# Cross-attention on one core: the third head's maximum ahead of a tile's end in some units, and another order of loads, splits and stack reads at the start

## The edit

In units with sums or a mask block, VectorE takes the third head's maximum before it finishes the tile, and in others after it, as before. The bias of an O tile is added ahead of both. Ahead of the loop, VectorE fills two rows of k_stack first and then splits Wk, scales and splits Wq; the Wv split is two units earlier. The sync engine's stores of the split weights and the reads of the first K and Q stacks are issued in earlier units. ScalarE makes one small copy first, and TensorE writes the four exponential banks from the first weight tile, 16 matmuls in place of 4.

```diff
@@ sync
+            load_raw(0, 1, NK - 1)
             load_weight(WvT, probs[:, 2], wv_loaded)
             load_weight(WoT, wo[:, :, :], wo_loaded)
...
-            load_raw(0, 1, NK - 1)
...
             for y in range(START, END):
-                if PLAN.stack_group(y) is not None:
+                if y == -13:
+                    scratch(0, (ctxT[:, 0:NG], q_stack[:, 2 * HG:3 * HG].bitcast(FP32)), wk_split,
+                            wk_scratch)
+                if y == -10:
+                    scratch(1, (total[:, :, :], rows[:, :, :]), wq_split, wq_scratch)
+                if y == -9:
+                    stack("K", 0)
+                if PLAN.stack_group(y):
                     stack("K", PLAN.stack_group(y))
                     stack("Q", PLAN.stack_group(y))
                 if PLAN.max_group(y) is not None:
                     move_maxes(PLAN.max_group(y))
-                if y == -10:
-                    scratch(0, (ctxT[:, 0:NG], k_stack[:, 2 * HG:3 * HG].bitcast(FP32)), wk_split,
-                            wk_scratch)
+                tile = PLAN.tile(y + 2)
+                if y < -7 and tile and tile[0] in "QK":
+                    load_weights(tile)
                 tile = PLAN.tile(y - 1)
                 if tile and tile[0] in "QK":
                     keep_halves(tile)
                 if y == -9:
-                    scratch(1, (total[:, :, :], rows[:, :, :]), wq_split, wq_scratch)
...
+                    stack("Q", 0)
...
@@ scalar
             act.wait_ge(consts_made, 5)
+            nc.scalar.copy(warm[:, :], eps_t[:, :]).then_inc(table_loaded, 1)
@@ vector
+            nc.vector.memset(k_stack[3 * D:3 * D + 2, :, :].bitcast(FP32),
+                             -1.0).then_inc(minus_ones, 1)
             dve.wait_ge(wk_loaded, FULL)
             first_tile(0, wk_raw[:, :, 0])
+            split(wk_raw, by_tile(ctxT[:, 0:NG]), by_tile(q_stack[:, 2 * HG:3 * HG]), wk_split)
...
             first_tile(1, wq_raw[:, :, 0])
...
-            split(wk_raw, by_tile(ctxT[:, 0:NG]), by_tile(k_stack[:, 2 * HG:3 * HG]), wk_split)
+            dve.wait_ge(consts_made, 7)
+            split(wq_raw, by_tile(total[:, :, :]), by_tile(rows[:, :, :]), wq_split)
 
             def prologue(y):
-                if y == -8:
-                    dve.wait_ge(consts_made, 7)
-                    split(wq_raw, by_tile(total[:, :, :]), by_tile(rows[:, :, :]), wq_split)
-                if y == -7:
+                if y == -9:
                     dve.wait_ge(wv_loaded, FULL)
                     split(probs[:, 2], wv_hi[:, :, :], wv_lo[:, :, :], wv_split)
+                if y == -8:
...
-                if y == -4:
-                    dve.wait_ge(wk_scratch, 2 * FULL)
-                    nc.vector.memset(k_stack[3 * D:3 * D + 2, :, :].bitcast(FP32),
-                                     -1.0).then_inc(minus_ones, 1)
...
+                ring_wanted = PLAN.sums(y) or PLAN.mask(y)
+                if tile and tile[0] == "O":
+                    bias_output(tile)
+                if ring_wanted:
+                    row_max(y, 2)
                 if tile:
                     finish_tile(tile)
-                row_max(y, 2)
+                if not ring_wanted:
+                    row_max(y, 2)
                 row_max(y, 3)
@@ tensor
+            pe.wait_ge(first_hi, 1)
+            for b in range(4 * HG):
+                mm = nc.tensor.matmul(exp_banks[:, b % HG], w_tile[:, 0, 0, 0],
+                                      w_tile[:, 0, 0].rearrange("p t c -> p (t c)"),
+                                      start=True, stop=True)
+            mm.then_inc(banks_written, 1)
+
             def prologue(y):
-                if y == -6:
-                    pe.wait_ge(wv_split, 2)
-                    for b in range(HG):
-                        mm = nc.tensor.matmul(exp_banks[:, b], wv_hi[:, 0, 0:P], wv_hi[:, 0],
-                                              start=True, stop=True)
-                    mm.then_inc(banks_written, 1)
```

More of the change, by code:

```diff
@@ L167, in xattn_program @@
         shift = sb("shift", [P, NC])
-        masked_t = sb("masked_t", [P, 1])
+        masked_t, warm = sb("masked_t", [P, 1]), sb("warm", [P, 1])
         eps_t, half_t = sb("eps_t", [P, 1]), sb("half_t", [P, 1])
@@ L185, in xattn_program @@
         wk_split, wq_split, wv_split = sem("wk_split"), sem("wq_split"), sem("wv_split")
-        banks_written = sem("banks_written")
+        banks_written, table_loaded = sem("banks_written"), sem("table_loaded")
         bv_wide = sem("bv_wide")
@@ L349, in _ @@
                 if y == -9:
-                    scratch(1, (total[:, :, :], rows[:, :, :]), wq_split, wq_scratch)
[L351 to L357, removed]
+                    stack("Q", 0)
+                tile = PLAN.tile(y + 2)
+                if y >= -7 and tile and tile[0] in "QK":
+                    load_weights(tile)
+                tile = PLAN.tile(y + 4)
+                if tile and tile[0] == "O":
+                    load_row(tile)
                 seq, at = y // UPS + 1, y % UPS
@@ L606, in by_tile @@
                 return t.rearrange("p n (t c) -> p t n c", t=NK).bitcast(FP32R)
+            nc.vector.memset(k_stack[3 * D:3 * D + 2, :, :].bitcast(FP32),
+                             -1.0).then_inc(minus_ones, 1)
             dve.wait_ge(wk_loaded, FULL)
             first_tile(0, wk_raw[:, :, 0])
+            split(wk_raw, by_tile(ctxT[:, 0:NG]), by_tile(q_stack[:, 2 * HG:3 * HG]), wk_split)
+            dve.wait_ge(qk_bias_loaded, 2 * FULL)
+            nc.vector.tensor_scalar(bq_s[:, :], bq_s[:, :], SCALE, None,
+                                    ALU.mult).then_inc(bq_scaled, 1)
             dve.wait_ge(wq_loaded, FULL)
@@ L614, in _ @@
             first_tile(1, wq_raw[:, :, 0])
-            dve.wait_ge(qk_bias_loaded, 2 * FULL)
-            nc.vector.tensor_scalar(bq_s[:, :], bq_s[:, :], SCALE, None,
-                                    ALU.mult).then_inc(bq_scaled, 1)
-            split(wk_raw, by_tile(ctxT[:, 0:NG]), by_tile(k_stack[:, 2 * HG:3 * HG]), wk_split)
+            dve.wait_ge(consts_made, 7)
+            split(wq_raw, by_tile(total[:, :, :]), by_tile(rows[:, :, :]), wq_split)
             def prologue(y):
-                if y == -8:
-                    dve.wait_ge(consts_made, 7)
-                    split(wq_raw, by_tile(total[:, :, :]), by_tile(rows[:, :, :]), wq_split)
-                if y == -7:
+                if y == -9:
                     dve.wait_ge(wv_loaded, FULL)
                     split(probs[:, 2], wv_hi[:, :, :], wv_lo[:, :, :], wv_split)
+                if y == -8:
                     dve.wait_ge(consts_loaded, 4 * FULL)
@@ L660, in turn_max, with bias_output @@
                     "p a h c -> p (a h c)").bitcast(FP32)).then_inc(max_turned, 1)
+            def bias_output(tile):
+                m = PLAN.o[tile]
+                dve.wait_ge(proj_done, PLAN.no[tile] + 1)
+                nc.vector.tensor_tensor(proj_bank[:, 0], proj_bank[:, 0], bo_all[:, :],
+                                        ALU.add).then_inc(o_biased, 1)
             def finish_tile(tile):
@@ L665, in finish_tile @@
                     m = PLAN.o[tile]
-                    dve.wait_ge(proj_done, PLAN.no[tile] + 1)
-                    nc.vector.tensor_tensor(proj_bank[:, 0], proj_bank[:, 0], bo_all[:, :],
-                                            ALU.add).then_inc(o_biased, 1)
                     dve.wait_ge(o_biased, m + 1)
```

## What the kernel has to compute

```python
Q = split_heads(x @ Wq.T + bq)
K = split_heads(ctx @ Wk.T + bk)
V = split_heads(ctx @ Wv.T + bv)
scores = einsum('bhqd,bhkd->bhqk', Q, K) / sqrt(32)
scores = where(mask[:, None] == 0, -1e9, scores)
c = einsum('bhqk,bhkd->bhqd', softmax(scores), V)   # heads joined again
y = c @ Wo.T + bo + x
out = (y - mean(y)) / sqrt(var(y) + 1e-5) * ln_g + ln_b
```

## Baseline

| | before |
|---|---|
| time, median of 3 runs | 1756.46 us (1754.41 to 1756.84) |
| time of the profiled execution | 1753.16 us |
| its span | 1751.4 us |
| PE busy | 1652.2 us (94%) |
| ACT busy | 1342.4 us (77%) |
| POOL busy | 1284.4 us (73%) |
| DVE busy | 1155.7 us (66%) |
| chain that ended last | PE 81%, DVE 7%, issue 4%, ACT 3% |
| mean granted TensorE clock | 0.982 |

### Its profile

How to read it: one execution, slowest core, us unless ns; L and a number is a source line. 1 busy time by engine, 2 the same in 40 slices (tenths; PEclk the granted TensorE clock), 3 DMA queues, 4 the chain that set the end, 5 groups by cost and what they waited for, 6 DMA issues and landing times.

```text
span 1751.4 us, 24771 instructions
## 1 busy us (share of the span) xinstructions
PE 1652.2 (94%) x7716; PEld 977.5 (56%) x7716; DVE 1155.7 (66%) x2835; ACT 1342.4 (77%) x1537; POOL 1284.4 (73%) x835
## 2 busy tenths in 40 slices
PE   3689999999999999999999999999999999999987
PEld 2456656565665656566565555656555565656532
DVE  4465676666667676666767667676766767676653
ACT  2078788887877878787787878778787878878774
POOL 3056577877877887787887787788778769778765
PEclk8799999999999999999999999999999999999998
DMA  9667577576766757766775866677586666656501
GB/s 335 181 170 215 156 208 197 185 201 196 207 184 198 210 171 206 205 194 179 203 213 161 226 193 198 174 215 206 156 231 188 197 187 202 206 156 193 165 19 66
DMA packets 181058, 330.65 MB, mean 189 GB/s; under 512 B 37440, under 2 KB 37440, under 8 KB 180928
## 3 DMA queue, kind: packets, MB, share of 16 engines
q1 hardware_dynamic: 180928, 329.08, 64.9%
HBM read 239.87 MB, written 89.13 MB: 188 GB/s over the span
## 4 chain that ended last, share of the span: by engine, by line
PE 81%; DVE 7%; issue 4%; ACT 3%; DMA 2%; POOL 2%; SPq 0%; DVEq 0%; POOLq 0%; ACTq 0%
PE proj_bank L913 43%; PE ring L811 11%; PE exp_banks L826 11%; PE ctx_bank L842 10%; PE ring L862 3%; DVE ring L650 3%; ACT qk_hi L550 2%; POOL total L422 1%; PE ring L871 1%; DVE proj_bank L667 1%; DMA stack_scratch<-qk_lo 1%; PE exp_banks L949 1%; DVE qk_lo L675 1%; POOL total L430 1%; DMA q_stack<-stack_scratch 0%
## 5 line engine op out<-in xcount | busy, mean ns | idle before, releaser
L650 DVE CUSTOM_DVE_ANT_0 ring<-ring,bias 128x512 f32<-128x512 f32 x1024 | 687.3, 712 | 320.7 <-PE ring L811 320.6
L530 ACT ACTIVATE probs<-exp_banks 128x1024 f32<-128x1024 f32 x512 | 523.7, 1023 | 282.1 <-PE exp_banks L826 282.0
L504 ACT CAST exp_banks<-biasT 128x1024 f32<-128x1024 bf16 x512 | 520.7, 1017 | 23.7 <-ACT probs L530 0.7
L826 PE MATMUL exp_banks<-q_stack,k_stack 98*128 98x512 f32 x1024 | 373.6, 447 | 5.4 <-ACT exp_banks L504 5.3
L811 PE MATMUL ring<-k_stack,q_stack 96*128 96x512 f32 x1024 | 331.6, 403 | 11.8 <-DVE maxes L650 8.3
L430 POOL TENSOR_TENSOR total<-total,probs 128x1024 f32<-128x1024 f32 x126 | 297.3, 2380 | 9.3 <-POOL total L422 0.4
L422 POOL TENSOR_TENSOR total<-total,probs 128x2048 f32<-128x2048 f32 x63 | 289.8, 4600 | 9.6 <-ACT probs L530 3.2
L422 POOL TENSOR_TENSOR total<-probs 128x2048 f32<-128x2048 f32 x63 | 290.4, 4609 | 0.1
L437 POOL CAST max_parts<-maxes 128x16 fp32r<-128x16 f32 x64 | 12.6, 196 | 370.5 <-DVE maxes L650 370.5
L842 PE MATMUL ctx_bank<-probs,v 128*32 128x512 f32 x2048 | 275.3, 610 | 0.7 <-DVE ctxT L708 0.7
L826 PEld LDWEIGHTS exp_banks<-q_stack,k_stack 98*128 98x128 f32 x1024 | 194.0, 191 | 110.0 <-issue 68.1
(11 more groups left out here) (77 smaller groups left out, 1861.0 us busy)
## 6 DMA issues: line engine op xcount, KB each, us to landing
w_tile<-w_scratch SPq DMA_DIRECT2D x126, 512.0 KB, 4.4
k_stack<-stack_scratch SPq DMA_DIRECT2D x192, 256.0 KB, 5.3
q_stack<-stack_scratch SPq DMA_DIRECT2D x192, 256.0 KB, 7.0
stack_scratch<-qk_hi SPq DMA_DIRECT2D x128, 256.0 KB, 2.1
stack_scratch<-qk_lo SPq DMA_DIRECT2D x128, 256.0 KB, 2.5
raw<-cT_dram SPq DMA_DIRECT2D x64, 256.0 KB, 4.9
raw<-xT_dram SPq DMA_DIRECT2D x64, 256.0 KB, 4.6
raw<-mask_dram SPq DMA_DIRECT2D x64, 256.0 KB, 4.4
```

What stands on the lines that cost most here:

```text
L504: nc.scalar.copy(exp_banks[:, 2 - 2 * wave:4 - 2 * wave, :], biasT[:, kc:kc + 1, :].to_broadcast([P, 2, L])).then_inc(seeded, 1)
L530: nc.scalar.activation(probs[:, u % PS, 2 - 2 * wave:4 - 2 * wave, :], exp_banks[:, 2 - 2 * wave:4 - 2 * wave, :], ACT.Exp).then_inc(exps, 1)
L650: nc.vector.tensor_tensor_reduce(out=ring[:, n % 2], in0=ring[:, n % 2], in1=bias[:, c], scale=1.0, scalar=LOWEST, op0=ALU.subtract, op1=A ...
L826: mm = nc.tensor.matmul(exp_banks[:, h], k_stack[0:3 * D + 2, at, kc * P:(kc + 1) * P], q_stack[0:3 * D + 2, at, :], start=False, stop=Tru ...
```

## Forecast, written ahead of the run

TensorE was taken to bound the steady part, with only its idle time to win. Gains of 21 + 4.8 + 4 + 1, about 30 us, less 1 us for new waits, gave 1756.5 - 29 = 1727.5 us, between 1716 and 1742.

## Measured

Change in run time: -2.5%.

| | before | after |
|---|---|---|
| time, median of 4 runs each | 1755.44 us | 1711.44 us (1710.19 to 1714.47) |
| ratio of the times, 95% interval | | 0.9751 (0.9734 to 0.9768) |
| time of the profiled execution | 1753.16 us | 1710.62 us |
| its span | 1751.4 us | 1708.8 us |
| PE busy | 1652.2 us (94%) | 1651.7 us (97%) |

The account below looks back on a forecast made before the run.

Parts of the forecast that it names:

- What bounds the kernel: Long stretch: TensorE is the bound, busy 1285.0 of 1310 us at full clock, so only its idle time can be won.
- The gain at the sums and the mask: Waits for the two-bank ring before sums and turned mask: 70% of the 30 us left is won, 21 us.
- The 30% that should come back: Rest of the 30 us, returning as waits for a low half written later in 48 units ending a K or Q tile.
- The way to end slower: Low half 0.7 us later holds the next projection in 48 units, 34 us; start gives 10 us: about 1780 us.
- The start: Before the long stretch: 4.8 us from the fill, 4 us from earlier reads, 1 us from maxima, less 1 us.
- VectorE's fill of k_stack: At the start: the 5.18 us fill moves to where VectorE waits for its first weight, winning 4.8 us.
- the earlier reads of the stacks: At the start: splits and stack reads come some 12 us earlier in the program; with busy DMA engines, only 4 us counted.
- maxima in the first mask units: At the start: taking the maxima earlier in these units should give another 1 us.
- new waits: At the start: waits the change adds, 1 us taken off the gain.
- The sum: Whole kernel: 21 + 4.8 + 4 + 1 = about 30 us, less 1 us; 1756.5 - 29 = 1727.5 us.

## Review

### Why the prediction missed: the right causes, and a gain counted too small

The main cause of the measured outcome is the order of the third maximum. The kernel works in 256 units, 16 for a sequence. In those with sums of the exponentials or with a turned mask block, TensorE had to wait for a place in the ring, the two PSUM banks that these share with the plain scores, until VectorE had read the third head's scores. VectorE now reads them before it finishes a tile, and TensorE no longer stalls there. With that order alone the kernel took 1717.6 us against 1755.5 us, 38.0 us less; with the new start alone it took 1746.2 us, 9.3 us less; the whole change gave 44.0 us.

**What bounds the kernel: right, but for one word.** The prediction said that TensorE bounds the long stretch and that only its idle time can be won there. TensorE's busy time went from 1285.0 to 1307.0 of 1310 us. Over 14 sequences with the same number of matmuls its idle time fell by 25.8 us, and its busy time fell too, from 1413.3 to 1406.8 us: 6.5 of the 32.3 us won stood inside the time that is shown as busy.

**The gain at the sums and the mask: right in its mechanism, and the term that missed.** The prediction took 30 us of listed waits, counted on 70% of them, and put down 21 us. The part from the first shifted score (the first matmul for the exponentials) to the last group's sums became 31.6 us shorter in the profiled executions, and 14 of its 16 sequences 32.3 us shorter, which is 2.3 us a sequence. The trace had 29.1 us of such waits in that part, not 30. Two things were wrong in the term.

- The wait in the list was taken for its whole price. A stalled group of sums delayed the next projection by 0.54 us where the list had 0.34 us, since the list counts from the modelled end of the matmuls ahead, and the next matmul can start 0.18 us before that end. With the third maximum late again in the units with sums alone, 15.1 us of listed waits came back in the 14 sequences, which became 23.8 us longer. At the mask it was the reverse: the early maximum in the mask units alone, in the new start, took 13.0 us of listed waits out of the 14 sequences and made them 9.8 us shorter. The sum of both lies above the list, so the 29.1 us were no ceiling, and a range that ended at 1716 us, 40.5 us below its start, had little room above them.
- The 30% that should come back as waits for the low half of a K or Q tile, which VectorE writes when it finishes the tile and for which the next projection waits, did not. The prediction itself named what stands between the two, the sums or the mask, and then took 9 us off all the same. After the first 93 us those waits are 1.4 us in the changed kernel, and 4.7 us with the new order alone. The low half had 0.62 us to spare at one such unit. With the early maximum in every unit, so also where nothing stands between, the kernel took 1736.6 us, 25.2 us more than the changed one; by the trace it was 0.26 us on average for each of the units where a K, Q or O tile ends without sums or mask. The condition in the change is what keeps this price away.

**The way to end slower** was a low half that holds the next projection in 48 units, 34 us. It did not come about in those 48, but the mechanism is real, as the run with the early maximum everywhere shows.

**The start: the size about right, one of its steps wrong.** The prediction had 4.8 us for VectorE's fill of k_stack, 4 us for the earlier reads of the stacks, 1 us for maxima in the first mask units and 1 us off for new waits, 8.8 us. The first shifted score came 11.4 us earlier.

- The fill moved alone brought that score 5.0 us forward, and put back into the new start it cost 7.0 us, more than its stall of 4.8 us. The granted clock from 66 to 85 us went with it: 0.81 before and 0.91 with the fill moved alone, 1.00 in the changed kernel and 0.82 in it with the fill put back, where 1.00 is the 2.4 GHz level throughout. It is not the fill alone that sets it, as it was 0.91 with the new order alone too, and how much of the 7.0 us it makes was not measured.
- The earlier reads gave 2.9 us (the first score at 51.1 in place of 54.0 us) where 4 were forecast, but not by the way that was forecast. The read of the Q stack, for which that score waits, was not issued earlier. The kernel before, and below it the changed one:

```profile
44.74 1.40 SPq L317 DMA_DIRECT2D q_stack<-stack_scratch  x3
```

```profile
27.94 0.60 SPq L306 DMA_DIRECT2D stack_scratch<-qk_lo  x1
...
36.64 0.69 ACT L556 ACTIVATE qk_hi<-proj_bank,bq_s 128x512 fp32r<-128x512 f32 x1 [14.26 <-DMA stack_scratch<-qk_lo]
...
38.85 0.43 SPq L306 DMA_DIRECT2D stack_scratch<-qk_lo  x1
...
45.72 1.27 SPq L317 DMA_DIRECT2D q_stack<-stack_scratch  x3
```

The stores of the split Wk and Wq were issued 8.4 and 10.7 us earlier, and the read of the K stack 6.7 us earlier, but ScalarE waited until 36.64 us for the store of K's low half before it wrote Q's high half, so Q's halves were stored 7 us later than before, and the program reads the Q stack only when they have landed. That read was issued 1.0 us later than before and landed 2.9 us earlier, now that the K stack's read was no longer in flight beside it. That the other read held it up before is argued, not tested alone.

- With the new order alone the first shifted score came 2.2 us earlier, rather than 1.

**The sum.** The terms make 29.8 us, or 1726.7 us; the prediction rounded them to 29 us and 1727.5 us. That changes nothing in the outcome.

**At the two ends of the long part** nothing was won: all of its 31.6 us, and 0.7 us more, lie in the 14 sequences. In its last 50 us, here in the kernel before and then in the changed one, the granted clock (third place from the end) was 0.88 and 0.76, and TensorE was busy for 39.5 and 43.4 us:

```profile
1667.70:1717.70 50.00, 39.47 (x163) 15.62 (x164) 25.73 (x65) 37.35 (x39) 39.73 (x30) 0.88 0.04 13
```

```profile
1624.70:1674.70 50.00, 43.44 (x160) 16.43 (x162) 24.93 (x64) 37.41 (x39) 39.72 (x30) 0.76 0.04 13
```

In the traces of the other six kernels the clock of the last 50 us before the last group's sums was 0.79 to 0.90, with the old order and the new alike, so no run here assigns this difference to the change.

### What to carry to other kernels

When an in-order engine waits for a shared buffer, look at what the reader of that buffer does just before it: moving one 0.7 us operation ahead of another, in the half of the 256 units that have sums or a mask block, won 38 us without any work taken away. Move it only where other work separates the delayed operation from its own reader; done everywhere, the same move gave 25 us back. Price a stall of pipelined matmuls by the distance from start to start, in a stalled and an unhindered case, up to the next piece of work, and not by the idle time in the list: here the one was above the list at the sums (0.54 us against 0.34) and below it at the mask (0.36 us against 0.39 to 0.48). And before counting on an earlier transfer, follow what its issue waits for: the Q stack's read stood earlier in the program and was issued 1.0 us later.

### What the runs showed of the hardware

- The idle time shown before a stalled matmul was 0.34 us where the delay from start to start was 0.51 us. Over 14 sequences with the same number of matmuls, all at a granted clock of 1.00, PE was busy for 1413.3 us in the kernel before and for 1406.8 us in the changed one, so 6.5 of the 32.3 us won there stood inside the busy time. The Trainium skill (Perfetto Trace Analysis, Identifying the Most-Contended Engine, and Trainium Kernel Development and Optimization, Performance Expectations) says that matmul busy time is a poor measure of how near a kernel is to its roofline, since matmuls are pipelined. The trace agrees in that the busy time of the same matmuls changed with the waits around them.
- A fill of two partitions by 6,144 float32 elements took VectorE 5.18 us, and a copy of 128 by 512 float32 elements 0.42 us:

```profile
38.90 0.42 DVE L628 COPY recipT<-bv_s 128x512 f32<-128x512 f32 x1
```

  The fill has 12 times the elements in a partition and a fifth of the elements in all, and it took 12 times as long.
- A read of the Q stack of three transfers took 9.2 us from its first issue to its last landing with the K stack's read issued 1.4 us ahead of it, and 5.4 us without it (a DMA share of 96% and 95% from 24 to 54 us).
